# A fused adaLN attention block: first-chunk exponentials, row sums and normed output in PSUM, first tile and MLP in plain fp32, a lead-in by tile and a new order of calls

## The edit

Chunk 0's second exponential overwrites its scores bank in PSUM, and VectorE adds it to chunk 1's (in SBUF) into the PSUM bank of the row sums. The normed output is written over the attention output's bank, and the residuals of row sums and normed output are made by VectorE; GpSimd makes chunk 1's residual. The first tile's q and k/v products, the output projections of steps 0 to 3 and 15, and the whole MLP use plain fp32 operands, one product in place of three. The lead-in loads, normalizes and transposes tile by tile; the second normalization's factor is folded into the norms of q and k and into v. The MLP's weights have their own SBUF places, Wo's high parts are made by ScalarE, and the products that only kept TensorE busy near the end are gone. The order of calls of every engine is new and written out.

```diff
@@ scalar: exponentials
-            def exps(i, c):
-                act.wait_ge(sim_done, KT * i + c + 1)
-                ...
-                act.activation(pr[:, c, :], ps_sim[c][:, :], ACT.Exp).then_inc(exp_done, 1)
-            def p_hi(i, c):
-                after(act, av_done, i - 1)
-                act.activation(p_h[:, i % 2, c, :], ps_sim[c][:, :], ACT.Exp).then_inc(ph_done, 1)
+            def exps0(i):
+                act.wait_ge(sim_done[0], i + 1)
+                after(act, av_done, i - 1)
+                act.activation(p_h[:, i % 2, 0, :], ps_sim[0][:, :], ACT.Exp).then_inc(ph_done[0], 1)
+                act.activation(ps_sim[0][:, :], ps_sim[0][:, :], ACT.Exp).then_inc(exp_done[0], 1)
+            def exps1(i):
+                act.wait_ge(sim_done[1], i + 1)
+                after(act, pl_done[1], i)
+                after(act, ss_done, i)
+                after(act, av_done, i - 1)
+                act.activation(pr[:, :], ps_sim[1][:, :], ACT.Exp).then_inc(exp_done[1], 1)
+                act.activation(p_h[:, i % 2, 1, :], ps_sim[1][:, :], ACT.Exp).then_inc(ph_done[1], 1)
@@ vector: residuals, row sums, normed output
+            def p_lo0(i):
+                dve.wait_ge(exp_done[0], i + 1)
+                after(dve, av_done, i - 1)
+                sub(p_l[:, i % 2, 0, :], ps_sim[0][:, :], p_h[:, i % 2, 0, :].bitcast(F32)).then_inc(pl_done[0], 1)
             def p_sum(i):
+                dve.wait_ge(exp_done[0], i + 1)
+                dve.wait_ge(exp_done[1], i + 1)
+                ...
+                after(dve, dln_done, i)
+                dve.tensor_tensor(ps_s[:, :], ps_sim[0][:, :], pr[:, :], ALU.add).then_inc(ss_done, 1)
             def sum_lo(i):
                 dve.wait_ge(ssh_done, i + 1)
+                sub(ss_l[:, :], ps_s[:, :], ss_h[:, :].bitcast(F32)).then_inc(ssl_done, 1)
             def o_norm(i):
                 ...
+                dve.tensor_tensor(on_place(i), (ps_q if i == END else ps_o)[:, :], rden[:, :], ALU.mult).then_inc(on_done, 1)
+            def o_lo(i):
+                dve.wait_ge(oh_done, split_out_before(i) + 1)
+                sub(o_l[:, i % 2, :], ps_o[:, :], o_h[:, i % 2, :].bitcast(F32)).then_inc(ol_done, 1)
@@ gpsimd
-            def p_sum(i): ...
-            def sum_lo(i): ...
-            def o_lo(i): ...
+            def p_lo1(i):
+                pool.wait_ge(ph_done[1], i + 1)
+                after(pool, av_done, i - 1)
+                sub(p_l[:, i % 2, 1, :], pr[:, :], p_h[:, i % 2, 1, :].bitcast(F32)).then_inc(pl_done[1], 1)
@@ tensor: scores wait for the bank's readers
             def scores(i, c):
-                after(pe, ph_done, KT * (i - 1) + c + 1)
+                ...
+                elif c == 0:
+                    pe.wait_ge(pl_done[0], i)
+                    pe.wait_ge(ss_done, i)
+                else:
+                    pe.wait_ge(ph_done[1], i)
@@ tensor: plain fp32
+            def q_first(i):
+                pe.wait_ge(wq_got[i], 16)
+                ...
+                for c in range(DC):
+                    last = pe.matmul(ps_q[:, :], xn_f[:, 0, c, :], wq_raw(i)[:, c, :], start=(c == 0), stop=(c == DC - 1))
+                last.then_inc(qproj_done, 1)
+            def out_plain(i):
+                ...
+                for h in range(GH):
+                    head = g * GH + h
+                    last = pe.matmul(out_bank(t), on[:, i % 2, h * P:(h + 1) * P], wo_raw(g)[:, h, :], start=(head == 0), stop=(head == HEADS - 1))
             def up(t):
                 ...
                 for m in range(DC):
                     cols = slice(m * P, (m + 1) * P)
                     for c in range(DC):
-                        pe.matmul(up_bank(t)[:, cols], wup_h[:, c, cols], ht_h[:, c, :], start=(c == 0), stop=False)
-                        pe.matmul(up_bank(t)[:, cols], wup_l[:, c, cols], ht_h[:, c, :], start=False, stop=False)
-                    ...
-                    for c in range(DC):
-                        last = pe.matmul(up_bank(t)[:, cols], wup_h[:, c, cols], ht_l[:, c, :], start=False, stop=(c == DC - 1))
+                        last = pe.matmul(up_bank(t)[:, cols], wup[:, c, cols], ht[:, c, :], start=(c == 0), stop=(c == DC - 1))
@@ lead-in by tile (vector, tensor)
+            def first_stats(j):
+                dve.wait_ge(x0_in[j], 16)
+                ...
+            def first_shift(j):
+                ...
+                dve.scalar_tensor_tensor(hx[:, j, :], sa_bank, 1.0, h0[:, j, :], ALU.mult, ALU.add, accum_out=hsum[:, j:j + 1]).then_inc(norm1[j], 1)
+            def first_mean(j):
+                ...
+                dve.tensor_scalar(diag[:, j, :], ident[:, :], hsum[:, j:j + 1], -1.0 / D, ALU.mult, ALU.mult).then_inc(norm1[j], 1)
+            def turn(j):
+                ...
+                for c in range(DC):
+                    pe.matmul(xf_bank(j, c), hx[:, j, c * P:(c + 1) * P], ident[:, :], start=True, stop=False)
+                pe.wait_ge(norm1[j], 9)
+                for c in range(DC):
+                    pe.matmul(xf_bank(j, c), fones[:, :], diag[:, j, :], start=False, stop=True).then_inc(xt_done[j], 1)
@@ tensor: order at the end
+            scores(15, 1)
+            scores(15, 0)
+            shared(1)
+            sums(14)
+            attend(14)
+            attend(15)
+            sums_last()
+            out_project(13)
+            out_project(14)
+            out_plain(15)
+            h_transpose(2)
+            up(2)
+            expert(2)
+            shared(2)
+            h_transpose(3)
+            last_logits()
+            up(3)
+            expert(3)
+            shared(3)
```

More of the change, by code:

```diff
@@ L195, in batch_of, with plain_out, split_out_before, wq_raw @@
             return tile_of(i) // KT
[L197 to L202, removed]
-        heads4 = "p (h n) -> p h n"
[L208 to L227, removed]
+        def plain_out(i):
+            return i < GROUPS or i == END
+        def split_out_before(i):
+            return sum(not plain_out(n) for n in range(i))
+        def wq_raw(g):
+            return w_in[:, g, :].rearrange("p (c n) -> p c n", c=DC)
+        def wo_raw(g):
+            return w_in[:, g, :].rearrange("p (h n) -> p h n", h=GH)
+        heads4 = "p (h n) -> p h n"
+        pair = "p (c n) -> p c n"
+        ca_bank, sa_bank = ps_sim[0][:, 0:D], ps_sim[1][:, 0:D]
+        rows_bank = ps_t[0:P // 2, 0:D]
+        late_bank = ps_x[:, 0:D]
+        def xf_bank(j, c):
+            return ((ps_x, ps_o), (ps_s, ps_out))[j][c][:, 0:P]
+        def kv0_bank(j):
+            return (ps_x, ps_s)[j][:, 0:2 * DH]
+        def kt0_bank(j):
+            return (ps_o, ps_out)[j][:, 0:P]
+        kv1_bank = ps_x[:, :].rearrange("p (j n) -> p j n", j=KT)
         def ht_bank(t):
@@ L266, in load_wq @@
             def load_wq(g):
[L267 to L275, removed]
+                sp.dma_start(wq_raw(g), wq_v[g]).then_inc(wq_got[g], 16)
@@ L286, in _ @@
[L286 to L296, removed]
@@ L330, in modulation_second, with warm, first_ca @@
+            def warm(products):
+                pe.wait_ge(fones_done, 1)
+                for _ in range(products):
+                    pe.matmul(ps_x[:, 0:P], fones[:, :], fones[:, :], start=True, stop=True)
+            def first_ca():
+                pe.wait_ge(c_chain, 3)
+                pe.wait_ge(ca_in, 16)
                 for c in range(DC):
-                    last = pe.matmul(second_bank[:, :], c_wide[:, c, 1, :], wmod_sb[:, 0, c, :], start=(c == 0), stop=(c == DC - 1))
-                last.then_inc(mod_mm, 1)
@@ new lines, in kv_first, with k_turn_first @@
+            def kv_first(j):
+                pe.wait_ge(wkv_got, 16)
+                for c in range(DC):
+                    pe.wait_ge(xf_done[c], j + 1)
+                for c in range(DC):
+                    last = pe.matmul(kv0_bank(j), xn_f[:, j, c, :], wkv_in[:, c, :], start=(c == 0), stop=(c == DC - 1))
+                last.then_inc(kv_done, 1)
+            def k_turn_first(j):
+                pe.wait_ge(kn_done, j + 1)
+                for c in range(DC):
+                    pe.wait_ge(xf_done[c], j + 1)
+                pe.transpose(kt0_bank(j), kn[:, 0, j, :], ident[:, :]).then_inc(kt_done, 1)
@@ L538, in _ @@
+                last.then_inc(shared_done, 1)
+            warm(WARM)
+            first_ca()
+            first_sa()
+            turn(0)
+            other_rows()
+            q_first(0)
+            kv_first(0)
+            turn(1)
             q_transpose(0)
-            k_transpose(0)
-            q_project(2)
+            q_first(1)
+            kv_first(1)
+            k_turn_first(0)
+            k_turn_first(1)
             scores(0, 0)
+            scores(0, 1)
             q_transpose(1)
-            scores(0, 1)
@@ L611, in _ @@
-            up(LAST)
-            expert(LAST)
-            shared(LAST)
+            out_plain(1)
+            out_plain(2)
+            sums(3)
+            scores(4, 0)
```

(398 more changed lines are left out.)

1437 lines of the change are left out of this document (649 added, 788 removed).

## What the kernel has to compute

```python
mod = (silu(c) @ wmod).reshape(16, 6, 1, 256)            # sa, ca, ga, sb, cb, gb; |ga|, |gb| at least 0.25
h = layernorm(x) * (1 + ca) + sa                         # x: (16, 256, 256)
# attention: 16 query heads of 128, one key/value head
xn = layernorm(h) * g_norm
q = l2norm(16 * (xn @ Wq)) * 4 ; k = l2norm(xn @ Wk) * 4 ; v = xn @ Wv
o = softmax(q @ k.T) @ v                                 # for each head
x = x + ga * (layernorm(o @ Wout) * g_out)
# MLP: top-2 gate (both weights are summed), one shared and one expert path
h = layernorm(x) * (1 + cb) + sb
w = sum(softmax(top2(h @ W_gate.T)))
x = x + gb * (relu(h @ W_up.T) @ W_down.T + w * (h @ W_expert))
```

## The kernel as it stood

| what | us |
|---|---|
| time, median of 2 runs | 178.99 (176.66 to 181.32) |
| profiled execution, its own time | 177.43 |
| its span, slowest core (others 165.8 to 175.6) | 175.6 |
| TensorE busy | 146.8 (84%) |
| VectorE busy | 146.8 (84%) |
| ScalarE busy | 108.3 (62%) |
| GpSimd busy | 80.2 (46%) |
| granted clock, mean of the core | 0.95 |

### Its profile

One profiled execution on the slowest core, in us unless ns is written; L12 is line 12 of the kernel. 1 busy time (PEld: TensorE's weight loads), 2 busy tenths in 40 slices (PEclk: granted clock), 3 DMA queues, 4 the chain that ended last, 5 costly groups with the idle time before them and its releaser, 6 DMA issues.

```text
span 175.6 us, 2496 instructions; the slowest of 8 cores (165.8 to 175.6 us)
## 1 busy us (share of the span) xinstructions
PE 146.8 (84%) x770; PEld 119.0 (68%) x770; DVE 146.8 (84%) x281; ACT 108.3 (62%) x251; POOL 80.2 (46%) x61
## 2 busy tenths in 40 slices
PE   7685590998589929789998979999999999938992
PEld 7431170875378827668886867989888899837891
DVE  0748499499988999999879998868989768999884
ACT  3141843588629917488697968777987949711420
POOL 2025592026856849335464942415093250855011
PEclk9969997599969996999999999999999999999999
DMA  5899966000202020007000000000000000001001
GB/s 134 153 227 236 345 195 203 3 0 6 60 0 62 0 60 0 0 6 221 18 4 2 0 2 0 0 4 0 0 0 30 6 0 0 2 2 34 0 0 60
DMA packets 7493, 9.09 MB, mean 52 GB/s; under 512 B 1076, under 2 KB 5686, under 8 KB 7480
## 3 DMA queue, kind: packets, MB, share of 16 engines
q1 hardware_dynamic: 7208, 8.93, 18.3%
q10 hardware_dynamic: 272, 0.00, 0.1%
HBM read 8.40 MB, written 0.53 MB: 51 GB/s over the span
## 4 chain that ended last, share of the span: by engine, by line
PE 37%; DVE 33%; issue 11%; ACT 7%; DMA 6%; SPq 4%; DVEq 0%; ACTq 0%
DVE p_l L876 6%; DMA w_in<-wq 6%; PE ps_t L388 3%; DVE q_l L876 3%; PE ps_o L429 2%; PE ps_sim L406 2%; PE ps_q L317 2%; PE ps_sim L403 2%; PE ps_q L318 2%; PE ps_q L319 2%; PE ps_o L430 2%; PE ps_sim L409 2%; DVE ss L1017 2%; PE ps_out L450 2%; DVE qn L1003 2%
## 5 line engine op out<-in xcount | busy, mean ns | idle before, releaser
L1361 POOL TENSOR_TENSOR ss_l<-ss,ss_h 128x512 fp32r<-128x512 f32 x15 | 21.6, 1437 | 39.3 <-ACT ss_h L619 39.3
L876 DVE TENSOR_TENSOR p_l<-pr,p_h 128x512 fp32r<-128x512 f32 x30 | 27.7, 951 | 0.3 <-ACT p_h L699 0.3
L1361 POOL TENSOR_TENSOR o_l<-on,o_h 128x512 fp32r<-128x512 f32 x15 | 20.5, 1365 | 14.3 <-ACT o_h L619 11.7
L694 ACT ACTIVATE pr<-ps_sim 128x512 f32<-128x512 f32 x32 | 18.9, 589 | 7.5 <-PE ps_sim L409 7.1
L699 ACT ACTIVATE p_h<-ps_sim 128x512 fp32r<-128x512 f32 x32 | 17.6, 599 | 0.0
L449 PE MATMUL ps_out<-wo_h,o_h 128*128 128x256 f32 x64 | 16.3, 285 | 0.2 <-DVE o_h L1048 0.2
L450 PE MATMUL ps_out<-wo_l,o_h 128*128 128x256 f32 x64 | 16.0, 284 | 0.0
L619 ACT ACTIVATE o_h<-on 128x512 fp32r<-128x512 f32 x13 | 8.2, 631 | 12.3 <-DVE on L1041 12.3
L406 PE MATMUL ps_sim<-q_l,k_h 128*128 128x512 f32 x32 | 13.0, 406 | 3.2 <-DVE q_l L876 3.2
L429 PE MATMUL ps_o<-p_h,v_h 128*128 128x512 f32 x30 | 12.8, 427 | 3.2 <-DVE on L1041 2.7
L388 PE MATMUL ps_t<-ident,qn 128*128 128x128 f32 x64 | 10.8, 295 | 5.2 <-DVE qn L1003 5.0
(11 more groups left out here) (250 smaller groups left out, 437.4 us busy)
## 6 DMA issues: line engine op xcount, KB each, us to landing
w_in<-wq SPq DMA_DIRECT2D x4, 512.0 KB, 11.2
w_in<-wo SPq DMA_DIRECT2D x4, 512.0 KB, 4.1
wmod_sb<-wmod SPq DMA_DIRECT2D x2, 512.0 KB, 10.9
mod<-late_rows SPq DMA_DIRECT2D x2, 512.0 KB, 4.6
xin<-x SPq DMA_DIRECT2D x2, 256.0 KB, 6.7
wmod_sb<-wmod SPq DMA_DIRECT2D x2, 256.0 KB, 4.7
out<-mlp SPq DMA_DIRECT2D x4, 128.0 KB, 1.7
wkv_in<-wkv SPq DMA_DIRECT2D x1, 256.0 KB, 6.6
```

Of the source, the lines that this page charges most:

```text
L694: act.activation(pr[:, c, :], ps_sim[c][:, :], ACT.Exp).then_inc(exp_done, 1)
L876: return dve.tensor_tensor(o, a, b, ALU.subtract)
L1361: return pool.tensor_tensor(o, a, b, ALU.subtract)
```

## Timing with the edit

The edit saved 12.5% of the run time.

The changed kernel takes 155.48 us (median of 11) against 180.46 us of the kernel before (median of 10, taken beside it): a ratio of 0.8753, 95% interval 0.8693 to 0.8813. The profiled execution has a span of 153.6 us (175.6 before).

The account below looks back on a forecast made before the run. Two engines were taken to share the limit, TensorE in the last steady stretch and VectorE in the middle, with waits at both ends. 179 - 7 (lead-in) - 5 (middle) - 3 (tail) = 164 us, between 156 and 172.

Parts of the forecast that it names:

- That VectorE leads in the middle and TensorE stands right behind it: Middle: VectorE is the fuller engine, busy 19.01 of 20 us against TensorE's 18.16.
- What the middle gains: Middle: dropped and cheaper residuals and splits, less work taken from GpSimd, save VectorE some 8 us, about 5 us showing.
- The lead-in, 7 us: Before the first scores: unsplit fp32 and normalization by tile take splits off the path; scores some 7 us earlier.
- Plain fp32 on TensorE, 4 us more, given back by the MLP: TensorE: query products and five output projections cost 4 us more; the MLP's 8 dropped products a tile give that back.
- The tail, 3 us: From 162.56 us to the end, 13 us: two residuals and their waits fall away for each tile, saving 3 us.
- The way to a slower kernel, 186 us: Each step's scores wait for two VectorE operations on chunk 0's bank: 22 us, less 15 gained; slower had chance 0.03.

## Looking back

### Why the prediction had the direction right and the middle too small

The forecast was 164 us, between 156 and 172, against 178.99 us; measured were 155.48 us against 180.46, just below that range, and the ratio 0.8753 on 178.99 gives 156.7, just inside it. The direction held, the gain (22.3 us by the ratio, for 15) was half as large again as forecast.

The main cause of the 22 us between the two spans is that VectorE was held by GpSimd in the kernel before, in the middle above all, and hardly is any longer: there its subtractions with both inputs in SBUF stood for up to 2.9 us while GpSimd read SBUF, TensorE waited (3.2 us for one such pair) and soon after ran at its lower clock for some 3 us. With those operands back in SBUF, engines and order as changed, the changed kernel took 165.9 us in place of 155.5; with GpSimd's share of the work put back too it took 171.8. These are runs on different chips; put beside the kernel before on each, the memory alone is worth 10 to 15 us and the division of work 3 to 6.

- **That VectorE leads in the middle and TensorE stands right behind it: right.** In the changed kernel TensorE is busy for 20.00 of every 20 us from 50 to 130 us. The middle is now as long as its products.
- **What the middle gains: the step that failed.** "30 residuals from SBUF cost VectorE 951 ns each; the same operation reading PSUM costs 685 ns" took a mean for a price. The median of the 30 was 682 ns and the longest 2877; both memories cost the same, and the excess sat in a few operations beside GpSimd's (4.55 us for a pair that takes 1.28). Read as a price, it hid that anything with two SBUF inputs could be held, small operations too (one on 128x2 numbers took 161 or 2406 ns; the shift of h, the same operation, 730 ns on average before and 501 after). VectorE's relief was 25.2 us, not 8: the exponentials' residuals gave 16.1, the Wo casts 4.7, the residuals from GpSimd cost 17.8, and some 22 us came from the rest, partly operations that are gone, partly holds. The middle got 12.3 us shorter, not 5. The kernel before with GpSimd's four Wo residuals cut to a sixteenth, with no other help to VectorE, took 166.5 us against 176.0; with memsets as long as those residuals in their place it took 167.3 against 173.2, and the longest of the exponentials' residuals was 686 ns.
- **The clock was left out.** Between 22 and 70 us TensorE's mean granted clock was 0.86 and 0.85 before, so it spent some 30% of these 48 us at 1.2 GHz, about half of it around the first scores, after a gap of 4.5 us in the lead-in, and half in the middle, after gaps of 2.7 and 3.2 us. In the changed kernel it is 1.00 there. An estimate: products that run for about 14 us at half of the clock would take 7 us at the full one, so at most 7 us were lost here, some 3.5 of them in the middle, and less where TensorE waited anyway. No run changed the clock alone.
- **The lead-in, 7 us: right in size,** 34.3 to 27.4 us. The reason given, splits taken off the path, is not shown. In the kernel before two held operations lie on the way to the first scores: 2.41 us for one on 128x2 numbers (0.16 at its shortest) and 2.98 us for a pair of 128x256 (0.49 each), each beside a Wq residual of GpSimd, some 4.3 us in excess. In the changed kernel VectorE's longest hold ahead of the scores is 1.2 us. So some 3 of the 7 us may be holds too; with placement and division put back, but the new lead-in kept, the scores still began at 26.4 us. The parts of the lead-in were not tried apart.
- **Plain fp32 on TensorE, 4 us more, given back by the MLP: the first too high, the second missed.** An output projection takes 1.73 us for 1.42, the two q products of a step of the first tile 1.72 to 1.78 us for 6 x 0.235 = 1.41: nine times 0.3, 2.8 us. The price of 868 ns a product came near by luck: it is the mean of four records that stand for two products, which together took 2.90 us at a granted clock of 0.65; at the full clock a product takes 0.86 to 0.89 us. The last tile's MLP took TensorE 3.00 us and takes 2.87, so the four tiles gave back some 0.5 us, not 4.
- **The tail, 3 us: the size came, not the reason.** From the transpose of the last two MLPs to the end it was 13.0 us and is 12.5: residuals gone, but dearer products in a row. The rest was gained ahead of it, between the last scores and that transpose.
- **The way to a slower kernel, 186 us, by holding chunk 0's scores bank for VectorE's two operations: no cost.** In the changed kernel ScalarE's first exponentials waited 2.4 us in all for their scores, and TensorE waited for none of VectorE's reads of that bank.
- **The order of calls.** With placement and division put back, the new order had a middle of 120.4 us, longer than the 115.3 us of the kernel before. Whether the old order would hold the gain with the new placement was not tried.

The Trainium skill, page "SBUF — State Buffer", section "Who interferes with whom", states that a VectorE instruction with two SBUF inputs contends with a GpSimd instruction that reads SBUF, not with one that only writes it; that one with at most one SBUF input does not contend, outside the modes that use two ports; and that the contention is over an exclusive lock. The traces agree on each point: 4.55 us for two residuals beside a 2.77 us subtraction, 1.28 us inside 2.98 us of memsets, 685 ns for operations with one input in PSUM beside a GpSimd kept as busy as before. The same section says that a cast can enter a two-port mode and so contend as well; the cast of Wo took 0.68 us at its shortest and 1.48 us beside a GpSimd subtraction.

### What to carry to other kernels

Read minimum, median and maximum of a group before taking its mean for a price: here a mean far above the median was a wait that the profile books as work, and the other engines' timelines at the long ones named its cause. Where VectorE and GpSimd both work, give each VectorE operation one PSUM operand if a bank can be spared, above all beside long GpSimd operations; here that was worth at least 10 us in 166. Moving an operation off GpSimd to VectorE can pay even where VectorE is the fuller engine, since it ran in half of the time there (0.69 us for 1.30); here that was worth 3 to 6 us.

### What the runs showed of the hardware that was not expected

- A held operation paid by the rest of GpSimd's instruction, not by its own size: one on two numbers per partition took 2.41 us in place of 0.16, beside a GpSimd subtraction of 2.41 us, and a 128x512 residual ended 0.55 us after the GpSimd subtraction that it had started beside.
- GpSimd memsets of 128x1024 (three in a row, 2.98 us) did not hold a VectorE subtraction with both inputs in SBUF (longest 686 ns); one subtraction of the same tile, 2.8 us, did (longest 2877 ns).
- In the kernel before, four GpSimd instructions of 11.2 us in all, cut to a sixteenth, gave back 9.6 us, though GpSimd was busy for 46% of the span only.
